# A banded attention and ffn block on one core: new orders of instructions, some tiles moved to ScalarE, and a score bank for unit 4's ffn

**Profile.** The page is one execution under the profiler, slowest core; times in us unless marked ns, Lnnn a source line. Parts: engine busy times, 40 slices in busy tenths (PEclk is TensorE's granted clock), DMA queues, the critical chain, the costliest instruction groups (busy, mean ns, idle before and its releaser), DMA issues.

```text
span 53.4 us, 1903 instructions
## 1 busy us (share of the span) xinstructions
PE 47.0 (88%) x717; PEld 38.7 (73%) x717; DVE 39.3 (74%) x175; ACT 28.2 (53%) x111; POOL 40.1 (75%) x70
## 2 busy tenths in 40 slices
PE   2999999999999996999999999999999997699200
PEld 2969975658769874859769848987899996699100
DVE  2987999989999998699900499171499932999800
ACT  0290533647494586996748975659902659100000
POOL 5845878489889899999999878708980995999300
PEclk9999999999999999999999999999999999999999
DMA  0489958940000000000000000005100606072894
GB/s 0 117 260 311 309 132 239 318 130 23 12 0 0 0 0 0 18 0 6 0 0 0 12 0 0 0 0 180 23 6 12 195 2 197 0 209 68 253 346 120
DMA packets 9251, 4.67 MB, mean 87 GB/s; under 512 B 517, under 2 KB 9242, under 8 KB 9242
## 3 DMA queue, kind: packets, MB, share of 16 engines
q1 hardware_dynamic: 8532, 4.20, 26.9%
q10 hardware_dynamic: 710, 0.34, 2.2%
HBM read 2.44 MB, written 2.10 MB: 85 GB/s over the span
## 4 chain that ended last, share of the span: by engine, by line
PE 65%; DVE 16%; POOL 9%; issue 3%; DVEq 1%; POOLq 0%
PE o_ps L901 9%; PE y_ps L908 7%; PE tz_ps L791 7%; PE s_ps L799 7%; PE s_ps L864 7%; PE tz_ps L776 6%; DVE res_out L602 5%; POOL xt L293 4%; PE o_ps L765 4%; DVE att L585 3%; POOL rstd L278 3%; DVE stats L526 3%; PE sx_ps L864 3%; PE tz_ps L765 2%; DVE meanvar L533 2%
## 5 line engine op out<-in xcount | busy, mean ns | idle before, releaser
L317 POOL TENSOR_TENSOR att<-att,x_sb 128x512 f32<-128x512 f32 (+1 forms) x9 | 10.2, 1150 | 3.5 <-DVE att L585 3.5
L574 DVE TENSOR_TENSOR sm<-s_ps,mask 128x480 f32<-128x480 f32 (+3 forms) x13 | 6.6, 560 | 6.0 <-PE s_ps L799 6.0
L278 POOL TENSOR_TENSOR rstd<-vareps,minus_half 128x2 f32<-128x2 f32 (+2 forms) x8 | 8.3, 1035 | 2.7 <-DVE vareps L539 2.5
L901 PEld LDWEIGHTS o_ps<-wv_sb,sxT 128*128 128x128 f32 x60 | 7.5, 192 | 2.1 <-issue 1.6
L445 ACT ACTIVATE sq_junk<-o_ps 128x128 f32<-128x128 f32 x30 | 7.9, 287 | 1.9 <-PE o_ps L901 1.8
L585 DVE SCALAR_TENSOR_TENSOR att<-o_ps,rstd,lnw_b 128x128 f32<-128x128 f32 x30 | 8.4, 342 | 0.0
L901 PE MATMUL o_ps<-wv_sb,sxT 128*128 128x128 f32 x60 | 7.9, 276 | 0.0
L526 DVE BATCH_NORM_STATS2 stats<-x_sb 128x6 f32<-128x128 f32 x32 | 7.6, 277 | 0.3 <-DMA x_sb<-in_L_attn_x_dram 0.3
L791 PE MATMUL tz_ps<-xtT,g_sb 128*128 128x512 f32 x14 | 7.7, 628 | 0.1
L293 POOL TENSOR_SCALAR xt<-x_sb,rstd,shift 128x128 f32<-128x128 f32 x15 | 7.3, 494 | 0.5 <-DVE shift L550 0.2
L302 POOL TENSOR_TENSOR rstd<-vareps,minus_half 128x4 f32<-128x4 f32 x7 | 7.1, 1020 | 0.5
(11 more groups left out here) (120 smaller groups left out, 82.9 us busy)
## 6 DMA issues: line engine op xcount, KB each, us to landing
x_sb<-in_L_attn_x_dram SPq DMA_DIRECT2D x7, 256.0 KB, 5.3
out_dram<-res_out SPq DMA_DIRECT2D x7, 256.0 KB, 2.2
x_sb<-in_L_attn_x_dram SPq DMA_DIRECT2D x2, 128.0 KB, 2.6
wqkv_sb<-in_L_attn_W_qkv_dram ACTq DMA_DIRECT2D x1, 128.0 KB, 2.8
out_dram<-res_out SPq DMA_DIRECT2D x1, 128.0 KB, 2.3
out_dram<-res_out ACTq DMA_DIRECT2D x1, 128.0 KB, 2.4
wqkv_sb<-in_L_attn_W_qkv_dram ACTq DMA_DIRECT2D x1, 64.0 KB, 3.3
wf_raw<-in_L_ffn_kernel_dram SPq DMA_DIRECT2D x1, 64.0 KB, 4.0
```

The lines of the kernel that those rows point to most:

```text
L278: nc.gpsimd.tensor_tensor(rstd[:, own], vareps[:, own], minus_half[:, 0:end - first], ALU.pow).then_inc(rstd_ready, 1)
L317: nc.gpsimd.tensor_tensor(att[:, own, :], att[:, own, :], x_sb[:, own, :], ALU.add).then_inc(resid_ready, 1)
L901: last = nc.tensor.matmul(bank[:, k * C:(k + 1) * C], sxT[:, col:col + C], wv_sb[:, :], start=True, stop=True)
```

**Old kernel.**

| What | Value |
|---|---|
| median of 3 runs | 55.42 us (54.91 to 55.66) |
| profiled execution: its time, its span | 55.19 us, 53.4 us |
| granted TensorE clock, as a share of full speed | 1.0 |
| busy over the span: TensorE, VectorE, GpSimd, ScalarE | 47.0, 39.3, 40.1, 28.2 us |
| busy from 10 to 20 us: TensorE, VectorE, GpSimd, ScalarE | 9.87, 9.78, 8.53, 6.42 us |
| busy from 20 to 30 us: the same | 9.54, 6.05, 9.67, 7.95 us |
| busy from 45.10 to 50.50 us: the same | 3.84, 5.38, 4.68, 0.39 us |
| shares of the chain that ended last | TensorE 65%, VectorE 16%, GpSimd 9% |

**Task.**

```python
xn = layernorm(x)                                   # x: 4 x 1024 x 128, float32
qkv = xn @ W_qkv + b_qkv                            # 128 -> 3 x 128
scores = (q @ k.T) / sqrt(128 * 32) * band          # band: 0 <= i - j < 32, no softmax
attn = layernorm(scores @ v) * ln_w + ln_b
s = max(abs(kernel)) / 7                            # int4 quantisation of the ffn weights
w = clip(round(kernel / s), -8, 7) * s
y = xn @ w + bias + (xn @ a) @ b
out = x + attn + y
```

**Change tried.** It reorders the instructions of all four engines. Beside that, it does these things:

- ScalarE normalises 12 tiles (6 before), VectorE 8 (11), GpSimd 12 (15); ScalarE's are now among the first ones, tiles 1, 0, 3 and 4.
- The group of tiles 16 to 23 becomes two groups of four, so there are nine groups.
- For tiles 0 to 3 VectorE now makes the same shift as for the others (the negated means of a group first, then one small operation a tile), so that any engine can use it.
- VectorE still copies k out of PSUM, now right behind the first of these shifts.
- On TensorE the transposition of tiles 0 and 1 moves behind g's product, that of the largest weight moves ahead of unit 1's transposition, and two filling matmuls go.
- Unit 4's ffn writes the score bank s_ps[2] in place of y_ps, and waits for that bank's last copy in place of the fourth output; in the tail the third row's mix moves ahead of unit 1's ffn, and unit 6's attention ahead of unit 2's ffn.

```diff
-        BY_ACT = (8, 14, 13, 22, 23, 24)
-        BY_DVE = (1, 0, 2, 3, 5, 6, 10, 17, 20, 27, 30)
-        BY_POOL = (4, 7, 9, 11, 12, 15, 18, 21, 16, 19, 26, 28, 25, 31, 29)
-
-
-        GROUPS_OF = ((0, 2), (2, 4), (4, 6), (6, 8), (8, 12), (12, 16), (16, 24), (24, 32))
+        BY_ACT = (1, 0, 3, 4, 15, 13, 19, 18, 23, 20, 28, 25)
+        BY_DVE = (2, 6, 9, 10, 22, 24, 27, 26)
+        BY_POOL = (5, 7, 11, 8, 14, 12, 17, 16, 21, 30, 31, 29)
+
+
+        GROUPS_OF = ((0, 2), (2, 4), (4, 6), (6, 8), (8, 12), (12, 16), (16, 20), (20, 24), (24, 32))
         OWN_SHIFT = 2
         SHIFT_BY_DVE = 4
-        NEGATED = (1, 0, 3, 2)
+        OWN_ORDER = (1, 0, 3, 2)
...
         def wait_shift(engine, t):
             g = group_of(t)
-            if g < SHIFT_BY_DVE:
+            if g < OWN_SHIFT:
+                engine.wait_ge(own_shift_ready, OWN_ORDER.index(t) + 1)
+            elif g < SHIFT_BY_DVE:
                 engine.wait_ge(shift_dve, g + 1 - OWN_SHIFT)
             else:
                 engine.wait_ge(shift_pool, g + 1 - SHIFT_BY_DVE)
...
             mask_ones()
+            inverse_deviation(0)
             mask_below()
-            inverse_deviation(0)
             inverse_deviation(1)
-            mask_above()
             inverse_deviation(2)
             inverse_deviation(3)
-            normalise(4)
+            normalise(5)
             normalise(7)
+            mask_above()
             inverse_deviation(4)
             first_shift(4)
-            normalise(9)
             normalise(11)
+            normalise(8)
             inverse_deviation(5)
             first_shift(5)
+            normalise(14)
             normalise(12)
-            normalise(15)
             inverse_deviation(6)
             first_shift(6)
-            normalise(18)
+            inverse_deviation(7)
+            normalise(17)
+            first_shift(7)
+            normalise(16)
+            inverse_deviation(8)
+            second_norm(0)
             normalise(21)
-            normalise(16)
-            normalise(19)
-            inverse_deviation(7)
-            second_norm(0)
-            first_shift(7)
+            first_shift(8)
             second_norm(1)
-            normalise(26)
+            normalise(30)
             add_x(0)
-            normalise(28)
-            normalise(25)
+            normalise(31)
             add_x(1)
-            normalise(31)
             normalise(29)
             second_norm(2)
             second_norm(3)
@@ -358,8 +360,8 @@
             second_norm(4)
             second_norm(5)
             add_x(4)
+            second_norm(6)
             add_x(5)
-            second_norm(6)
             last_second_norm(0)
             last_second_norm(1)
             add_x(6)
...
             bias_column()
             act.dma_start(a_sb[:, :], lora_a).then_inc(a_in, 16)
+            normalise(1)
             evacuate_q()
+            normalise(0)
             evacuate_v()
+            normalise(3)
             evacuate_g()
             first_xT(0, tz_ps)
+            evacuate_wv()
             first_xT(1, sx_ps)
+            normalise(4)
             first_z(0, tz_ps)
-            evacuate_wv()
             first_z(1, sx_ps)
             evacuate_xT(1)
-            normalise(8)
             evacuate_z(1)
             evacuate_xT(2)
             evacuate_sx(0, sx_ps)
-            normalise(14)
+            normalise(15)
             normalise(13)
             evacuate_z(2)
+            evacuate_a()
             evacuate_xT(3)
+            normalise(19)
+            normalise(18)
             evacuate_sx(1, sx_ps)
-            evacuate_a()
             evacuate_z(3)
             square_sums(0, o_ps[0])
             evacuate_xT(4)
-            normalise(22)
             normalise(23)
+            normalise(20)
             square_sums(1, o_ps[1])
             evacuate_z(4)
+            normalise(28)
             evacuate_mix(1, 0)
             evacuate_mix(1, 1)
+            evacuate_mix(1, 2)
             evacuate_xT(5)
-            normalise(24)
-            evacuate_mix(1, 2)
+            evacuate_mix(1, 3)
+            normalise(25)
             evacuate_wf()
-            evacuate_mix(1, 3)
             evacuate_z(5)
             square_sums(2, o_ps[0])
             evacuate_xT(6)
+            evacuate_z(6)
             square_sums(3, o_ps[1])
-            evacuate_z(6)
             evacuate_mix(2, 0)
+            evacuate_xT(7)
             evacuate_mix(2, 1)
-            evacuate_xT(7)
             evacuate_mix(2, 2)
+            evacuate_z(7)
             evacuate_mix(2, 3)
             square_sums(4, o_ps[0])
-            evacuate_z(7)
             square_sums(5, o_ps[1])
             evacuate_mix(3, 0)
             evacuate_mix(3, 1)
...
-            def negate_shift(t):
+            def negate_means(g):
+                own = slice(*GROUPS_OF[g])
+                dve.wait_ge(stats_ready, g + 1)
+                nc.vector.tensor_scalar(negated[:, own], meanvar[:, own, 0], -1.0, None, ALU.mult).then_inc(negated_ready, 1)
+
+            def own_shift(t):
                 dve.wait_ge(rstd_ready, group_of(t) + 1)
-                nc.vector.scalar_tensor_tensor(negated[:, t:t + 1], meanvar[:, t, 0:1], rstd[:, t:t + 1], ones[:, 0:1],
-                                               ALU.mult, ALU.subtract).then_inc(negated_ready, 1)
+                dve.wait_ge(negated_ready, group_of(t) + 1)
+                nc.vector.scalar_tensor_tensor(shift[:, t:t + 1], negated[:, t:t + 1], rstd[:, t:t + 1], ones[:, 0:1],
+                                               ALU.mult, ALU.add).then_inc(own_shift_ready, 1)
 
             def normalise(t):
-                if group_of(t) < OWN_SHIFT:
-                    dve.wait_ge(negated_ready, NEGATED.index(t) + 1)
-                    nc.vector.tensor_scalar(xt[:, t:t + 1, :], x_sb[:, t:t + 1, :], rstd[:, t:t + 1],
-                                            negated[:, t:t + 1], ALU.mult, ALU.subtract).then_inc(xt_dve, 1)
-                else:
-                    wait_shift(dve, t)
-                    nc.vector.tensor_scalar(xt[:, t:t + 1, :], x_sb[:, t:t + 1, :], rstd[:, t:t + 1],
-                                            shift[:, t:t + 1], ALU.mult, ALU.add).then_inc(xt_dve, 1)
+                wait_shift(dve, t)
+                nc.vector.tensor_scalar(xt[:, t:t + 1, :], x_sb[:, t:t + 1, :], rstd[:, t:t + 1],
+                                        shift[:, t:t + 1], ALU.mult, ALU.add).then_inc(xt_dve, 1)
...
             add_eps(0)
             moments(2)
             moments(3)
+            negate_means(0)
             aggregate(1)
-            negate_shift(1)
-            negate_shift(0)
+            own_shift(1)
+            evacuate_k()
             add_eps(1)
-            normalise(1)
-            normalise(0)
             moments(4)
             moments(5)
-            evacuate_k()
+            own_shift(0)
             aggregate(2)
             moments(6)
             add_eps(2)
+            negate_means(1)
             moments(7)
-            negate_shift(3)
-            negate_shift(2)
+            own_shift(3)
             aggregate(3)
+            own_shift(2)
+            add_eps(3)
             normalise(2)
-            add_eps(3)
-            normalise(3)
             first_minus(2)
             moments(8)
             first_plus(2)
+            dve.wait_ge(wf_in, 16)
+            link(1, nc.vector.tensor_reduce(amax, wf_raw[:, :], AX.X, ALU.max, apply_absolute_value=True))
             moments(9)
+            first_minus(3)
             moments(10)
-            first_minus(3)
+            first_plus(3)
             moments(11)
-            first_plus(3)
-            normalise(5)
             normalise(6)
             aggregate(4)
-            dve.wait_ge(wf_in, 16)
-            link(1, nc.vector.tensor_reduce(amax, wf_raw[:, :], AX.X, ALU.max, apply_absolute_value=True))
             moments(12)
             add_eps(4)
             moments(13)
             moments(14)
             moments(15)
-            dve.wait_ge(gmax_done, 1)
-            link(2, nc.vector.tensor_reduce(gmax, s_ps[2][:, 0:C], AX.X, ALU.max))
             mask_scores(0, 1, 0, 0, 3 * REACH)
             mask_scores(0, 2, 1, 0, C)
             aggregate(5)
-            dve.wait_ge(dve_chain, 2)
-            link(3, nc.vector.tensor_scalar(q0, gmax, 1.0 / QMAX, None, ALU.mult))
+            moments(16)
+            normalise(9)
+            add_eps(5)
             normalise(10)
-            add_eps(5)
-            moments(16)
-            dve.wait_ge(dve_chain, 3)
-            link(4, nc.vector.scalar_tensor_tensor(e7a, q0, -(QMAX + 1.0), gmax, ALU.mult, ALU.add))
+            dve.wait_ge(gmax_done, 1)
+            link(2, nc.vector.tensor_reduce(gmax, s_ps[2][:, 0:C], AX.X, ALU.max))
             moments(17)
             moments(18)
             moments(19)
             moments(20)
+            dve.wait_ge(dve_chain, 2)
```

(96 more changed lines are left out.)

**Outcome.** New time over old: 1.0148, so slower.

The changed kernel takes 56.31 us (median of 4 runs, 55.66 to 57.36) beside 55.18 us for the kernel before: a ratio of 1.0148 with a 95% interval of 1.0077 to 1.0218, so it is slower by about 0.8 us. The profiled execution is its slowest run (57.36 us, span 55.5 us); the ratios and their intervals leave disturbed runs out, the medians do not.

What follows compares the result with a forecast made beforehand. It took TensorE's chain of waits from 20.69 to about 45 us as fixed, then VectorE in the tail. Gains of 0.2, 0.4 and 0.1 us sum to 0.7: 55.42 - 0.7 = 54.7 us, 8 times in 10 between 53.9 and 55.6.

Steps and rivals of the forecast that it cites:

- The tail: Last stretch: the new bank removes a TensorE wait, but VectorE is busy throughout; earlier start 0.3 us plus a tenth, 0.4 us won.
- the same instructions after as before: In the tail: VectorE is busy 5.38 of 5.40 us with unchanged instructions, so little beyond an earlier start can be won.
- TensorE's wait of 0.78 us: In the tail, before unit 4's ffn: TensorE waits for VectorE's fourth output; the new bank takes this wait away.
- the earlier start: In the tail: VectorE's work begins some 0.3 us sooner by the new place of unit 6's attention.
- Unit 4: Before its transposition at 20.69 us: halved power group and two tiles given to ScalarE let TensorE begin earlier, 0.2 us won.
- the work behind 20.69 us: From 20.69 to about 45 us: the chain of waits stays on TensorE and the change leaves that work as is.
- The start: Earlier copy of k frees g by some 0.6 us, but ScalarE's tiles 3 and 4 cost about 0.45 each: 0.1 won.
- The way to the other side: ScalarE's six more tiles delay copies TensorE needs: 1.5 us net cost, 56.9 us; slower by over 2% given 0.10.

**Why the prediction was wrong.**

The forecast was 54.7 us, 0.7 us faster, added up from three gains: 0.4 us in the tail, 0.2 us in an earlier start of unit 4, 0.1 us at the start. The kernel takes 56.31 us, 0.8 us slower by the ratio. So 1.5 us lie between the two.

The main cause that the runs show is in the tail, which was to win 0.4 us and by itself lost 0.4 us: **VectorE's add of epsilon for the first half of unit 7, two elements wide, is held until GpSimd's add of x is done.** It takes 0.70 us there and 0.17 us where it stood before; its twin for the second half takes 0.15 to 0.20 us. The change moved GpSimd's add for unit 5 behind unit 6's power, and VectorE's add behind the first half of unit 6's norm, and so brought the two together. The new tail alone, in the kernel before, cost 0.39 us (55.72 against 55.33 us, ratio 1.0087, 1.0045 to 1.0128); with that one line moved ahead of unit 6's norm the cost was gone (55.37 us, ratio 1.0004, 0.9957 to 1.0052). The same move brought the changed kernel to 55.54 us, ratio 1.0018 (0.9968 to 1.0068). The Trainium skill, page "SBUF — State Buffer", section "Who interferes with whom", says that a tensor_scalar of VectorE in a two-port mode and a GpSimd instruction take the same pair of SBUF ports, and that the one that comes second is blocked for the whole of the other. For GpSimd's add of x the traces agree: the held add ends at 47.02 us, GpSimd's at 47.00 us; and the norms, with one input in PSUM, run beside it unhindered. For GpSimd's power of four columns they don't: the same VectorE add took 0.17 us in the middle of one that lasted 1.02 us. Which mode VectorE was in, no run shows.

How much of the changed kernel's own loss this is stays open. Moving the line took nearly all of it away, but putting the whole old tail back, which removes the held add too, took away nothing (56.25 us, ratio 1.0147, 1.0069 to 1.0225), and in the changed kernel with twelve small squares added the same move won 0.15 us, within the noise. Only four runs stand behind the changed kernel's time, and four behind the one with the old tail.

A second loss stands beside it, seen in traces and not undone by a run: behind VectorE's last output the span goes on for 3.5 to 3.9 us in the changed kernel, with one filler back, with the add moved and with the old tail, against 2.5 to 2.9 us in the kernel before, with a filler less, with the new tail and with its add moved. One of 16 DMA engines ends late. With the old tail put back VectorE ends 0.21 us earlier than in the kernel before, and the span ends 0.8 us later. That an instruction fetch falls on that store is seen; that it is the reason is argued only: squares added to ScalarE did not move it, and with twelve of them it fell on the last stores without a long stretch of one engine alone. The page "Runtime: NRT & Kernel Launch" of the Trainium skill, section "Instruction fetch mechanics", says that each engine fetches its instructions in blocks over a DMA queue of its own; the profile shows such packets, but not whose.

Point by point:

- *The tail (0.4 us won).* The step that failed is the one that took VectorE's work in the tail as fixed, "the same instructions after as before", so that only an earlier start could change its end: the durations were those of the kernel before, and they hold beside the GpSimd instructions that ran there. TensorE's wait of 0.78 us did go, as foreseen, and the earlier start was there: VectorE begins its last stretch 3.5 us behind the ffn of unit 1 and the third mix (45.79 - 42.31 us), where it was 3.7 us (45.01 - 41.30 us). Then 0.53 us were lost in the held add. From the scores of units 4 and 5 to VectorE's last output it was 21.04 us before and 21.24 us after; with the add moved, 21.03 us. So by these profiles even the undisturbed tail gains nothing.
- *Unit 4 (0.2 us won).* The mechanism, a shorter power and fewer tiles of GpSimd ahead of unit 4's transposition, was right and the size too small: from the first scores to that transposition 9.96 us became 9.50 us, 0.46 us won (9.83 to 10.02 us in the five profiles without the change's start and middle, 9.50 to 9.54 us in the six with them). But the prediction left the work behind 20.69 us as it was, and the next stretch, to the scores of units 4 and 5, went from 8.76 to 9.10 us (8.76 to 8.77 us in those five, 9.02 to 9.10 us in those six): a normalisation was held by GpSimd's add in the same way (1.12 in place of 0.34 us) and TensorE waited 0.94 us behind it. Net 0.1 us. No run took this hold away.
- *The start (0.1 us won).* The copy of k came earlier, but g (made of the weights of q and k) did not: ScalarE's tile 3 stood ahead of it. In executions without a late start the first scores come at 10.46 to 10.80 us, against 10.69 to 10.96 us in the kernels with the old start, bar one at 11.69 us: about as forecast, though the two ranges overlap.
- *The end of the stores.* The sum had no term for what lies behind VectorE's last output; it took that as fixed, without a reason. It grew from 2.9 us by 0.6 to 1.0 us.
- *The way to the other side (56.9 us, by ScalarE's six more tiles in front of copies that TensorE waits for).* The sign was that of the result, and the sum was off: three or four waits of 0.45 us are 1.35 to 1.8 us, and net of the gains of 0.7 us they give 56.1 to 56.5 us, not 56.9. That the measured time lies near these bounds is luck: in the changed kernel's trace TensorE's waits for ScalarE's copies are 0.3 us each at most, and the longer new wait of 0.94 us comes from VectorE and GpSimd meeting, which the prediction did not name.

In traces, one profile a kernel: 0.1 us (start) and 0.46 us won, 0.34 us lost in the middle, 0.20 us in the tail, and 0.6 to 1.0 us behind it, together 0.6 to 1.0 us lost; measured were 0.8 us. By the traces, then, the end of the stores is the largest loss, and by the runs the held add is the only one that an edit undid.

**What to carry to other kernels.**

When an order changes, ask of every VectorE instruction with all its data in SBUF which GpSimd instruction will run beside it: here an add of two elements lasted until a GpSimd pass over 512 columns was done. Durations from a profile hold for their neighbours in that profile, so a sum that reorders two engines needs a look at which pairs now meet. And the time behind the last output is not a constant: look at the last store's rate as well as its issue.

**What the runs showed of the hardware.**

- A two-element tensor_scalar of VectorE took 0.70 us beside GpSimd's tensor_tensor over 512 columns, and a 128-column one 1.12 us in place of 0.34 us; each ended within 0.1 us of GpSimd's instruction. scalar_tensor_tensor with one input in PSUM was not held. Nor was the two-element tensor_scalar beside GpSimd's power of four columns: 0.17 us within its 1.02 us.
- GpSimd's making of the mask (0.6 us), moved by the change, ran beside two small tensor_scalars of VectorE at the start (5.18 and 10.22 us in the changed kernel's trace) that took 0.36 and 0.44 us in place of 0.15 to 0.16 us. Together with the two above they lose 1.8 us, more than the 1.3 us by which VectorE is busier.
- The last stores of 128 KB landed in 2.3 and 2.4 us at about 340 GB/s in the kernel before, and in 3.7 and 3.3 us where one of 16 DMA engines went on alone, at about 20 GB/s.
- With a spare tile of 64 bytes a partition declared ahead of most others in SBUF, and six tiny squares, the rate of the last stores fell from about 340 to some 270 to 300 GB/s. The Trainium skill, page "DMA: Bandwidth & Descriptors", section "How a descriptor splits into AXI transactions", says that the first transaction of a descriptor that doesn't start at a multiple of 256 bytes also fetches the bytes from the boundary below, which are not used but still cost beats of the bus. That would fit if the tile moved the outputs off such a boundary; no run shows where they lie, and none moved the tile alone.
- TensorE's first products with g took 1.06 and 1.03 us in the profile of the changed kernel (0.60 and 0.67 us in that of the kernel before), 1.06 and 0.82 us in that of one other kernel with the same start, and 0.60 to 0.75 us in those of three more; the granted clock reads 1.00 there in the changed kernel and in the kernel before.
